# Attention scores for two pairs of images at a time, a reordered end of the attention, and rounding by a conversion to bytes

### What is the reference?

```python
h = tok(x)                                # 16x16 patches of 5 shifted copies, layernorm, @ W + b: 16 tokens per image
h = concat([h, txt], axis=1)              # 32 images x 48 tokens x 192
# attention, 12 heads of 16
qkv = layernorm(h) @ w_qkv;  q, k, v = its parts, by head
attn = (q @ k.T) * 16 ** -0.5
attn = attn * (1.0 - temperature * eye(48))
attn = softmax(attn, axis=-1)
h = h + (attn @ v, heads joined) @ w_proj + b_proj
# feed-forward in whole numbers
q = clip(round(layernorm(h) / 0.02), -128, 127)
acc1 = q @ W1.T + b1                      # 192 -> 768
g_in = clip(round(acc1 * 0.004) - 10, -128, 127)
g_out = gelu_lut[g_in + 128]              # the table has 64 entries
h = h + ((g_out + 120) @ W2.T) * 0.0001 + b2
```

### Which lines change?

1. Scores are computed for two pairs in one go. Three lots of eight products each (pair 0 heads `j < 4`, pair 1 heads `j < 4`, then `j` of 4 and 5 of both) replace four lots of eight and four; both pairs' products lie in PSUM at the same time, so pieces are closer together (352 instead of 384). The order of all engines' instructions is rewritten for rounds of two pairs, and the projection computes its last third of the columns first.
2. At the end of the attention, the subtraction and the division of pair 15 move from GpSimd to VectorE; the products with the values of the last three pairs get PSUM banks of their own; the copy of `wsum` and the loading of the square root's table on ScalarE (`a.sqrt` on `warm`) come after the last copy of the attention's outputs.
3. The rows normalised by the second layernorm are written as int8, and one `tensor_copy` to bfloat16 replaces the clip and the rounding by addition and subtraction of a large constant.

The diff without most of its unchanged lines (its parts follow in the order GpSimd, ScalarE, VectorE, TensorE), the declarations of two semaphores and the order in which the masks are copied:

```diff
-PIECE_AT = ((4, 0, 2, 3, 5, 1), (2, 3, 0, 4, 1, 5))
-PIECE = 384
+PIECE_AT = ((0, 4, 2, 5, 1, 3), (0, 3, 1, 4, 2, 5))
+PIECE, FIRST_PIECE = 352, (0, 160)
+MASK_COPIES = (((0, 4), (2, 5), (1, 3)), ((0, 1), (2, 4), (3, 5)))
 def slot_of(head, buf):
...
+B_LAST = {NI - 3: 3, NI - 2: 4, NI - 1: 5}
...
+        q8 = sb("q8", [P, 2, GT, E], I8)
...
                                  rs[:, buf].unsqueeze(2).broadcast_to([P, HEADS, NTOK]),
                                  ALU.mult).then_inc(divided, 1)
-            def step(i, buf):
-                if exists(i):
-                    shift(i, buf)
-                if exists(i - 1):
-                    divide(i - 1, 1 - buf)
...
             for t in range(TT):
                 add_bias(t)
-            for i in range(NI + 1):
-                step(i, i % 2)
...
+            for i in range(0, NI, 2):
+                shift(i, 0)
+                if exists(i + 2):
+                    shift(i + 1, 1)
+                divide(i, 0)
+                if exists(i + 2):
+                    divide(i + 1, 1)
             pool.wait_ge(cb_ready, 1)
...
             def exp(i, buf):
-                act.wait_ge(shifted, i + 1)
+                if i == NI - 1:
+                    act.wait_ge(shifted_last, 1)
+                else:
+                    act.wait_ge(shifted, i + 1)
...
-            def pt_copy(i, buf):
+            def pt_copy(i, buf, parts=(0, 1)):
...
-                for n, (bank, pairs) in enumerate(((B_PT + 1, slice(4, PAIRS)), (B_PT, slice(0, 4)))):
+                for n in parts:
+                    bank, pairs = ((B_PT + 1, slice(4, PAIRS)), (B_PT, slice(0, 4)))[n]
...
             def aot_copy(i):
...
-                o = ps[0:EC, B_O, AT_O:AT_O + C2 * 2 * NTOK].rearrange("p (c m k) -> p c m k", c=2, m=2)
+                bank, at = (B_LAST[i], 0) if i in B_LAST else (B_O, AT_O)
+                o = ps[0:EC, bank, at:at + C2 * 2 * NTOK].rearrange("p (c m k) -> p c m k", c=2, m=2)
...
             q_copy(0)
             w_copy(0)
             w_copy(1)
-            q_copy(2)
...
-            def step(i, buf):
...
+            def steps(i):
...
+                if exists(i - 3):
+                    pt_copy(i - 3, 1)
+                if exists(i - 4):
+                    aot_copy(i - 4)
                 if exists(i - 2):
-                    pt_copy(i - 2, buf)
-                if exists(i):
-                    exp(i, buf)
-                if exists(i - 3):
-                    aot_copy(i - 3)
-                if buf == 0 and exists(i):
-                    v_copy(i)
-                if buf == 1 and exists(i + 3):
-                    q_copy(i + 3)
+                    pt_copy(i - 2, 0, (0,))
+                if exists(i + 2):
+                    q_copy(i + 2)
                 if i == 0:
                     w_copy(2)
                     w_copy(3)
...
-            for i in range(NI):
-                step(i, i % 2)
+                if exists(i - 2):
+                    pt_copy(i - 2, 0, (1,))
+                exp(i, 0)
+                if exists(i - 3):
+                    aot_copy(i - 3)
+                exp(i + 1, 1)
+                if exists(i + 2):
+                    v_copy(i)
...
+            for i in range(0, NI, 2):
+                steps(i)
+            pt_copy(NI - 3, 1)
+            aot_copy(NI - 4)
+            v_copy(NI - 2)
+            pt_copy(NI - 2, 0)
+            aot_copy(NI - 3)
+            pt_copy(NI - 1, 1)
+            aot_copy(NI - 2)
+            aot_copy(NI - 1)
             act.wait_ge(wsum_bank, 1)
             a.copy(wsum[:, :], ps[:, B_SUM, 0:E]).then_inc(wsum_ps, 1)
-            a.sqrt(warm[:, :], rstd[:, 0:1]).then_inc(sqrt_table, 1)
-            pt_copy(NI - 2, 0)
-            aot_copy(NI - 3)
-            aot_copy(NI - 2)
-            pt_copy(NI - 1, 1)
-            aot_copy(NI - 1)
+            a.sqrt(warm[:, :], var1[:, 0:1]).then_inc(sqrt_table, 1)
             n_steps = act.value_load(steps_i[0:1, 0:1], min_val=0, max_val=LUT)
...
-                    a.activation(qn[:, gi % 2, k], h[:, t], ACT.Identity, bias=bq[:, t:t + 1],
+                    a.activation(q8[:, gi % 2, k], h[:, t], ACT.Identity, bias=bq[:, t:t + 1],
...
             def mask(i, buf):
-                dve.wait_ge(scores_ps, i + 1)
+                dve.wait_ge(scores_ps, i + 2 - buf)
...
-                                ps[:, B_S:B_S + 5, :].rearrange("p b k -> p (b k)")[:, 0:PAIRS * PIECE].rearrange(
+                                ps[:, B_S:B_S + 5, :].rearrange("p b k -> p (b k)")[:, FIRST_PIECE[buf]:FIRST_PIECE[buf] + PAIRS * PIECE].rearrange(
...
                 v.reciprocal(rs[:, buf], rs[:, buf]).then_inc(rs_ready, 1)
             dve.wait_ge(dve_consts, 2)
+            def shift_last():
+                dve.wait_ge(max_ready, NI)
+                v.tensor_tensor(sm[:, 1], sm[:, 1], mx[:, 1].unsqueeze(2).broadcast_to([P, HEADS, NTOK]), ALU.subtract).then_inc(shifted_last, 1)
...
+            def divide_last():
+                rows = pr[:, (NI - 1) % 4, :, 0:NTOK]
+                dve.wait_ge(rs_ready, NI)
+                v.tensor_tensor(rows, rows, rs[:, 1].unsqueeze(2).broadcast_to([P, HEADS, NTOK]), ALU.mult).then_inc(divided_last, 1)
...
             own_keys(0)
-            mask(0, 0)
-            row_max(0, 0)
-            own_keys(2)
...
-            def step(i, buf):
-                if exists(i + 1):
-                    mask(i + 1, 1 - buf)
-                    row_max(i + 1, 1 - buf)
-                row_sum(i, buf)
-                if buf == 1 and exists(i + 3):
-                    own_keys(i + 3)
...
-            for i in range(NI):
-                step(i, i % 2)
+            for i in range(0, NI, 2):
+                for buf in range(2):
+                    mask(i + buf, buf)
+                    row_max(i + buf, buf)
+                if exists(i + 2):
+                    own_keys(i + 2)
+                if not exists(i + 2):
+                    shift_last()
+                row_sum(i, 0)
+                row_sum(i + 1, 1)
+            divide_last()
             dve.wait_ge(wsum_ps, 1)
...
             def normalize_last(gi):
...
-                    v.tensor_scalar(qn[:, gi % 2, k], h[:, t], rq[:, t:t + 1], bq[:, t:t + 1],
+                    v.tensor_scalar(q8[:, gi % 2, k], h[:, t], rq[:, t:t + 1], bq[:, t:t + 1],
...
             def quantize(gi):
...
-                then(v.tensor_scalar(qr[:, gi % 2], qn[:, gi % 2], -128.0, 127.0, ALU.max, ALU.min))
...
-                v.tensor_scalar(qb[:, gi % 2], qr[:, gi % 2], MAGIC, MAGIC, ALU.add, ALU.subtract).then_inc(qb_ready, 1)
+                v.tensor_copy(qb[:, gi % 2], q8[:, gi % 2]).then_inc(qb_ready, 1)
             def steps_of(gi, chunks=range(FC)):
...
-                for bank, at in ((B_QA, 0), (B_QB, 2 * P)):
-                    for c in range(C2):
-                        mm(ps[:, bank, 0:4 * NTOK], wqkv[:, c, at:at + P], images(c, i, 4), start=(c == 0), stop=(c == 1))
...
-                            last = mm(ps[KPAD * b:KPAD * b + KPAD, bank, AT_C:AT_C + 2 * NTOK], wqkv[:, c, at:at + KPAD], images(c, i + b, 2),
-                                      start=(c == 0), stop=(c == 1), tile_position=(0, KPAD * b))
+                            mm(ps[KPAD * b:KPAD * b + KPAD, bank, AT_C:AT_C + 2 * NTOK], wqkv[:, c, at:at + KPAD], images(c, i + b, 2),
+                               start=(c == 0), stop=(c == 1), tile_position=(0, KPAD * b))
+                for bank, at in ((B_QA, 0), (B_QB, 2 * P)):
+                    for c in range(C2):
+                        last = mm(ps[:, bank, 0:4 * NTOK], wqkv[:, c, at:at + P], images(c, i, 4), start=(c == 0), stop=(c == 1))
...
             def project_values(i):
...
-            def scores(i, buf):
+            def scores(i):
...
-                pe.wait_ge(q_ready, i + 2 - buf)
-                pe.wait_ge(k_ready, i + 2 - buf)
-                if later(i, 1):
+                pe.wait_ge(q_ready, i + 2)
+                pe.wait_ge(k_ready, i + 2)
+                if later(i, 2):
...
-                for pairs in (range(4), range(4, PAIRS)):
+                for lot in (((0, 0), (0, 1), (0, 2), (0, 3)), ((1, 0), (1, 1), (1, 2), (1, 3)), ((0, 4), (0, 5), (1, 4), (1, 5))):
...
-                        for j in pairs:
-                            at = PIECE * PIECE_AT[buf][j]
+                        for buf, j in lot:
+                            at = FIRST_PIECE[buf] + PIECE * PIECE_AT[buf][j]
...
-                last.then_inc(scores_ps, 1)
+                last.then_inc(scores_ps, 2)
             def turn_probs(i, buf):
-                pe.wait_ge(divided, i + 1)
+                if i == NI - 1:
+                    pe.wait_ge(divided_last, 1)
+                else:
+                    pe.wait_ge(divided, i + 1)
...
-                    pe.wait_ge(aot_ready, 2 * (min(i + 1, NI) - 2) if i < NI - 1 else 2 * (NI - 1))
+                    pe.wait_ge(aot_ready, 2 * (min(i, NI - 2) - 1))
...
             def values(i, buf):
```

(69 more changed lines are left out.)

### Where does the old version spend its time?

How to read it: one execution, slowest core, us unless ns; L and a number is a source line. 1 busy time by engine, 2 the same in 40 slices (tenths; PEclk the granted TensorE clock), 3 DMA queues, 4 the chain that set the end, 5 groups by cost and what they waited for, 6 DMA issues and landing times.

```text
span 150.8 us, 4703 instructions
## 1 busy us (share of the span) xinstructions
PE 136.4 (90%) x1888; PEld 110.4 (73%) x1888; DVE 106.9 (71%) x276; ACT 83.2 (55%) x197; POOL 84.9 (56%) x111
## 2 busy tenths in 40 slices
PE   7989989999999879999999999989689998799970
PEld 5179756889878768888888888868478994658660
DVE  6629999989996686877777777779400899991530
ACT  0037695965673464756565656565952046685720
POOL 7991999958764365565556556557610000448551
PEclk9999999999999999999999999999999999999999
DMA  2999999800000000000000000000000000000025
GB/s 74 301 303 245 262 330 226 254 10 0 0 0 0 4 4 0 4 0 7 4 0 4 0 4 4 4 2 4 0 0 4 0 4 0 2 0 2 26 82 209
DMA packets 4936, 8.98 MB, mean 60 GB/s; under 512 B 1489, under 2 KB 2546, under 8 KB 4914
## 3 DMA queue, kind: packets, MB, share of 16 engines
q1 hardware_dynamic: 4050, 6.71, 15.6%
q10 hardware_dynamic: 816, 1.78, 4.4%
q0 software_dynamic: 48, 0.20, 0.3%
HBM read 7.50 MB, written 1.18 MB: 58 GB/s over the span
## 4 chain that ended last, share of the span: by engine, by line
PE 63%; DVE 16%; ACT 13%; issue 5%; POOL 1%; DVEq 0%; POOLq 0%
PE ps L1160 8%; PE ps L1285 8%; PE ps L1265 8%; PE ps L1335 5%; PE ps L1269 4%; PE ps L1318 4%; PE ps L1225 4%; ACT vb L724 4%; PE ps L1421 4%; PE ps L1434 3%; PE ps L1170 3%; PE ps L1307 3%; ACT wa_mem L740 2%; DVE stats L1052 2%; DVE h L1048 2%
## 5 line engine op out<-in xcount | busy, mean ns | idle before, releaser
L588 POOL TENSOR_TENSOR wa_mem<-wa_mem,mx 128x576 f32<-128x576 f32 x16 | 18.4, 1152 | 25.1 <-DVE mx L1008 25.1
L1160 PE MATMUL ps<-ones 128*128 128x128 f32 x122 | 18.6, 305 | 1.0 <-POOL ones L501 1.0
L615 POOL TENSOR_TENSOR h<-h,cb 128x192 f32<-128x192 f32 x12 | 6.7, 593 | 22.4 <-DVE qb L1083 22.4
L595 POOL TENSOR_TENSOR xs_mem<-xs_mem,rs 128x576 f32<-128x576 f32 x16 | 18.5, 1155 | 1.4 <-DVE rs L1016 1.4
L1001 DVE TENSOR_TENSOR wa_mem<-ps,dmask 128x576 f32<-128x576 f32 x16 | 12.1, 757 | 9.0 <-PE ps L1307 9.0
L1160 PEld LDWEIGHTS ps<-ones 128*128 128x128 f32 x122 | 17.0, 216 | 1.6 <-POOL ones L501 1.0
L1318 PE MATMUL ps<-ident,xs_mem 128*128 128x128 f32 x96 | 13.9, 281 | 0.9 <-ACT xc_mem L746 0.9
L1265 PE MATMUL ps<-hnt_mem,wqkv 96*128 96x192 f32 x64 | 12.4, 337 | 1.1 <-ACT w2t L705 1.1
L1014 DVE TENSOR_REDUCE rs<-xs_mem 128x12 f32<-128x576 f32 x16 | 11.9, 744 | 1.8 <-ACT xs_mem L731 1.8
L740 ACT COPY wa_mem<-ps 128x192 f32<-128x192 f32 (+1 forms) x32 | 12.0, 400 | 2.0 <-PE ps L1318 1.3
L1285 PE MATMUL ps<-wqkv,hnt_mem 96*64 96x96 f32 x256 | 12.3, 249 | 0.5 <-DVE wa_mem L994 0.5
(11 more groups left out here) (171 smaller groups left out, 291.2 us busy)
## 6 DMA issues: line engine op xcount, KB each, us to landing
wa_mem<-in_L_tok_W SPq DMA_DIRECT2D x14, 108.0 KB, 7.1
h<-in_txt SPq DMA_DIRECT2D x1, 768.0 KB, 7.7
wa_mem<-in_L_tok_W ACTq DMA_DIRECT2D x6, 108.0 KB, 7.8
w1i<-in_L_ffn_W SPq DMA_DIRECT2D x1, 576.0 KB, 5.2
w2i<-in_L_ffn_W SPq DMA_DIRECT2D x1, 576.0 KB, 6.8
out_h<-wa_mem SPq DMA_DIRECT2D x3, 192.0 KB, 2.5
wa_mem<-in_L_tok_W SPq DMA_DIRECT2D x7, 72.0 KB, 6.9
xs_mem<-in_x ACTq DMA_DIRECT2D x1, 432.0 KB, 5.4
```

Source lines behind the costliest of these rows:

```text
L588: gp.tensor_tensor(sm[:, buf], sm[:, buf], mx[:, buf].unsqueeze(2).broadcast_to([P, HEADS, NTOK]), ALU.subtract).then_inc(shifted, 1)
L595: gp.tensor_tensor(pr[:, i % 4, :, 0:NTOK], pr[:, i % 4, :, 0:NTOK], rs[:, buf].unsqueeze(2).broadcast_to([P, HEADS, NTOK]), ALU.mult).the ...
L1160: mm(ps[:, bank, 0:P], ones[:, :], ones[:, :], start=True, stop=True)
```

### How fast was the old version?

| what | value |
|---|---|
| time, median of 3 runs | 153.09 us (153.07 to 154.13) |
| the profiled execution: its own time, and its span | 152.63 us, 150.8 us |
| granted TensorE clock, mean | 0.998 |
| busy share of the span: TensorE, VectorE, GpSimd, ScalarE | 90%, 71%, 56%, 55% |
| starts of three projections two pairs apart (line 1265, chain of waits) | 78.69, 86.21, 93.74 us |
| scores of pair 15 end; last output copy ends; output projection begins | 103.39; 114.63; 115.02 us |
| one subtraction on GpSimd (line 588); one masking of as many elements on VectorE (line 1001) | 1152 ns; 757 ns |

### What did the forecast say?

The prediction took TensorE to bound the attention loop and VectorE the rounding stage after it. It summed 0.7 + 3.6 + 1.1 = 5.4 us off 153.09, so 147.7 us, between 145.7 and 150.3.

### Did it help?

New time over old: 0.9616, so faster.

The changed kernel takes 147.63 us (median of 4 runs, 147.07 to 147.79), the kernel before 153.25 us beside it (153.07 to 154.13): a ratio of 0.9616, 95% interval 0.957 to 0.9662, so 5.6 us less. The profiled execution took 147.07 us with a span of 145.3 us; granted clock 0.996.

The account below looks back on a forecast made before the run.

Parts of the forecast that it names:

- 0.7 forecast for both: Attention rounds: up to 1.5 us gained over six rounds, cut to 0.7 us for tight waits and a later first round.
- 3.6 forecast: End of the attention: reordered waits, last scores about a round's tail earlier and the table load moved, 3.6 us in all.
- TensorE bounds the loop, with hardly an idle gap: Attention loop: the chain of waits follows TensorE through a two-pair round, projections starting 7.53 us apart.
- the third lot removes 0.25 us per round because it fills four row groups: Scores: both pairs' remaining heads fill four row groups, removing about 0.25 us per round, up to 1.5 us over six.
- the first round starts 0.4 us later and a reserve for tight waits: Attention rounds: first starts about 0.4 us later, and key copy, value projection and probabilities' turn wait tightly; 0.7 us kept.
- The feared round of 8.4 us: Rival, attention rounds: pairing makes waits the bound, 8.4 instead of 7.5 us, total 153.5 us or more; slower 0.03.
- the copy of the weight sums, the table load and the square root, 1.84 us, leave the chain: End of the attention: these 1.84 us move behind the last three pairs' copies, where the output projection hides them.
- subtraction and division of pair 15 on VectorE save 0.39 us each: End of the attention: pair 15's subtraction and division take VectorE about 0.76 us instead of GpSimd's 1.15 us.
- the last output copy comes 10.5 us after the last scores: End of the attention: laying out the waits puts that copy some 10.5 us after the last scores instead of 11.2.
- the clip falls out of VectorE's chain in groups 0 and 1, in group 2 nothing: Rounding stage after the attention: the 0.57 us clip goes in two groups, 1.1 us; TensorE sets group 2's pace.

### Why was the prediction right, and which of its steps were not?

The forecast was 147.7 us and 147.63 were measured, and the direction and the three places of the gain were right. That the number came out so close is luck: two of its terms were off by more than a microsecond in opposite directions. Cut at equal work, the attention and what follows shrank by 6.0 us in the traces: 0.25 in the start and 2.17 in the five rounds (0.7 forecast for both), 2.39 at the end of the attention (3.6 forecast), 1.19 in the second layernorm's stage (1.1 forecast). The trace of the changed kernel reached the attention 0.5 us later, which is within the spread of that earlier stretch.

The main cause is less time on TensorE, which sets the pace of the attention. A round went from 7.53 to 7.09 us, above all because the scores of its two pairs, with a wait behind them, went from 1.19 to 0.81 us. At the end of the attention TensorE stood idle for 2.89 us before and 0.64 after. Rounds and end are worth about the same; the clips that left VectorE's chain are third.

- **Forecast: TensorE bounds the loop, with hardly an idle gap.** Right on the engine, and the gap was small, 0.10 us of a round of 7.53, but it was part of the gain. In the kernel before, the values of every second pair began 0.15 us late, because they needed a copy of probabilities that stood behind the copy of V on ScalarE. The new order has 0.03 us of waiting in a round. The chain of waits did not stay on TensorE, either: in each round it went to ScalarE's copies for 1.4 us (91.81 to 93.19), and the forecast passed over that. No run put the copies back in their old order, so this part is read from the traces.
- **Forecast: the third lot removes 0.25 us per round because it fills four row groups.** The size was nearly right, the cause mostly not. The forecast took the 0.25 us of eight weight loads as their cost, but they had begun 0.08 us before the sixteen ahead of them ended. The scores of two pairs, without waits, went from 2 x 0.52 to 0.81 us. With the pairs still scored in one go but heads 4 and 5 again in lots that fill two row groups, they took 0.91 us and the round 7.19 instead of 7.09 us. So the lots are worth 0.10 us, and scoring both pairs in one go 0.13 us. The Trainium skill, TensorEngine Tiling (Array Packing), section Tiling Modes, says that changing the tiling mode drains TensorE. One change fewer per round agrees with these 0.13 us, but no run shows the drain by itself.
- **The order inside the projection had no term.** With the old order put back the round took 7.24 instead of 7.09 us, so by the trace it gives 0.15 us a round; the medians (147.59 against 147.63 us) do not show it. Against the kernel before it counts for less. From the start of the projection to the first matmul behind the next turn, the timelines have 3.11 us before, 3.21 in the new round with the old order inside the projection, and 3.06 in the changed kernel. So of the 0.43 us by which a round shrank, 0.38 are the scores with their wait and 0.05 the projection with its turn.
- **Forecast: the first round starts 0.4 us later and a reserve for tight waits.** Neither came. The start of the attention took 0.25 us less: before, the projection of pairs 4 and 5 had waited 1.08 us for copies of the feed-forward weights, which the forecast had not counted against the old order. The new waits between key copy, value projection and probability copy cost 0.03 us a round. Together with the items above this is why 0.7 us became 2.42. The feared round of 8.4 us was 7.09; by the forecast's own figures it would have left 153.1 us rather than 153.5, as 0.9 us over six rounds is 5.4.
- **Forecast: the copy of the weight sums, the table load and the square root, 1.84 us, leave the chain.** They did, but in the new order they are worth less: with them put back ahead of the last copies, the stretch up to the output projection grew by 1.19 us. The rest would have run while TensorE was busy with values and clock-keeping. In the traces the load took 1283 ns, began within 0.02 us of the end of the copy ahead of it and was followed by the square root as closely. The Trainium skill, ScalarE: Activation LUTs, section What ACT_TABLE_LOAD costs, gives about 1283 ns for the load and about 1380 ns of drain with each switch to another set of tables. The load agrees; no such drain shows around it, and the measurement decides.
- **Forecast: subtraction and division of pair 15 on VectorE save 0.39 us each.** Half right. With both back on GpSimd the stretch up to the output projection grew by 0.43 us: the subtraction pays, the division had 1.2 us of slack behind another pair's values. On VectorE the subtraction took 0.76 us as forecast, the division 0.94.
- **Forecast: the last output copy comes 10.5 us after the last scores.** It came 11.3 us after them (99.01 to 110.32), where the kernel before had 11.2. This is the step that failed most clearly, and the mis-sized term is the clock-keeping, matmuls whose results nobody reads: the change itself had raised it from two to four matmuls ahead of the last values (eight records in the trace, 1.09 us of the chain). Without them the last output copy came 10.4 us after the last scores, the stretch from the last projection of the rounds to the output projection was 0.92 us shorter, the granted clock stayed at 1.00 and the kernel took 146.58 us. The forecast does not list its waits, so that it left these matmuls out is inferred from the size.
- **The rest of the end.** The forecast of 3.6 us less these 0.7 left 2.9 us for the last scores to come earlier; at equal work they came 2.46 us earlier. Of the 2.39 us that the end gained, 1.19 are the table and 0.43 the engine of the last subtraction, by the runs that put each back. The other 0.77 us were not tested apart. The traces show where they can lie: two waits of TensorE for ScalarE's copies, 0.77 and 0.61 us, are gone, and one of 0.57 us for GpSimd's divisions came in. That this is due to pair 15 having its scores together with pair 14 fits, but no run shows it.
- **Forecast: the clip falls out of VectorE's chain in groups 0 and 1, in group 2 nothing.** Right. The stretch from the output projection to the first feed-forward layer of group 1 shrank by 1.19 us, the conversion from bytes took 0.56 us like the rounding that it replaced, and from the first layer of group 1 to the end both kernels took 18.57 us. With the clip and the float rounding put back, that stretch grew by 1.55 us, of which a gap of 0.36 us on VectorE is not explained, and the kernel took 148.92 us.

### What carries over to other kernels?

When a step moves from one item to two at a time, price its start as well as its inside: of the 0.23 us by which two pairs' scores became shorter, 0.13 came from one start fewer and 0.10 from the better packing. Where a chain of waits leaves the bottleneck engine, look for that engine's own idle times (the brackets of the timeline) before calling it saturated. When stages are compared by cutting two traces at the same event, see that equal work lies behind the cut. An operation taken out of the chain is worth what the next wait leaves of it, and filler matmuls at the end of a stage belong in the sum like any other instruction.

### What did the runs show of the hardware?

Small matmuls of 32 x 64 pieces were issued in lots. The eight weight loads of a lot that fills two row groups of the array were drawn as 0.25 us, the sixteen of lots that fill four as 0.23, but the eight began 0.08 us before the sixteen had ended. In one go with others such lots cost less still: the same 48 records took 0.91 instead of 2 x 0.52 us. Without four of the clock-keeping matmuls (eight records) ahead of the output projection the granted clock there stayed at 1.00, its upper level. On VectorE, turning 768 bytes per partition into bfloat16 took 0.56 us, no less than the float32 rounding of as many elements; ScalarE wrote three rows of 192 as bytes in 1.42 us, as it had in float32.
